# The signs of the leaf run beside the two factorisations and the first twisted part, not beside the second bracketing loop

## The chip, the cores and the metric

One Trainium2 chip, 8 cores, all running the same program on 16 of the 128 batches each. The metric is the device time of the slowest core in microseconds: 704.22 us (median of 3 runs, 703.8 to 704.25) for the kernel before.

## The reference

```
h = relu(layernorm(x)); x = x + gnn(h, adj)           # x: 128 x 120 x 512
# in gnn:
Ln = dinv * (diag(degv) - A) * dinv
_, U = eigh(Ln)                                       # 120 x 120, all eigenvectors, signs as LAPACK's
out = relu(einsum('vn,bvd->bnd', U, h) @ W1 + b1) @ W2 + b2
g_x, theta_x, phi_x = 1x1 convolutions of out (g and phi max-pooled by 2)
y = softmax(theta_x @ phi_x) @ g_x
z = batchnorm(conv(y)) + out
result = einsum('nv,bvd->bnd', U, z) + z
```

## The kernel before

Every core does the whole eigendecomposition by itself and then its 16 batches. The matrix is made tridiagonal in 118 steps (to about 380 us), and beside that VectorE follows the sweeps of a QL iteration on a leaf of 15 rows, from which the signs of the vectors are found. Then VectorE brackets the 120 eigenvalues by counting signs at tried shifts (`bisect`, two loops), computes pivots in runs of 15 (`factors`), a vector by a twisted factorisation (`twisted`), and both once more. The operations of a second chain are issued one after each operation of the first: a generator yields after each operation, and at each yield the other generator issues one. In the kernel before, `late_sweeps` and then `leaf_signs` run beside `bisect`. `leaf_signs` goes to PE and back six times (`turn_sweeps`, `join_sweeps`); PE is in order and has these ahead of the 16 first products of the layer norm, and `spread_sign` among them; those products, their transposes and ScalarE's part of the layer norm need nothing of VectorE.

Of the kernel before, what the change touches and what calls it, by code (L numbers as in the profile page):

```python
# [6 lines left out]

# [2 lines left out]

# [10 lines left out]
N, D, HID, CORES = 120, 512, 128, 8  # L23
# [20 lines left out]
REFINE, LEAF_REFINE = (1, 3), 2  # L44
RUN = 15
# [6 lines left out]
def shape_constants():  # L52

    p = np.arange(P)[:, None]
    n = np.arange(N)[None, :]
    parts = {
        "ident": p == np.arange(P)[None, :],
        "ones": np.ones((P, P)),
        "above": p < n,
        "last": np.broadcast_to(p == N - 1, (P, P)),  # L60
        "index": np.broadcast_to(n, (P, N)),
        "row": p,
        "frac": np.broadcast_to(np.arange(1, TRIED_MOST + 1)[None, :], (P, TRIED_MOST)),
        "spread": p * TRIED_FIRST + np.arange(1, TRIED_FIRST + 1)[None, :],
        "tiny": np.full((P, 1), 1e-30),
    }
    at, col, arrays = {}, 0, []
    for name, v in parts.items():
        at[name] = (col, col + v.shape[1])
        col += v.shape[1]  # L70
        arrays.append(v.astype(np.float32))
    return np.ascontiguousarray(np.concatenate(arrays, 1)), at
# [27 lines left out]
def gnn_block(nc, x, adj, W1, b1, W2, b2, g_w, g_b, th_w, th_b, ph_w, ph_b, wo_w, wo_b,  # L100
              bn_gamma, bn_beta, bn_mean, bn_var, consts, out):
    _, at = shape_constants()
    with ExitStack() as ctx:
        def sb(name, *shape):
            return ctx.enter_context(nc.sbuf_tensor(name, list(shape), F32))
# [4 lines left out]
        def sem(name):  # L110
            return ctx.enter_context(nc.semaphore(name))

        bank = [ctx.enter_context(nc.psum_tensor(f"bank{i}", [P, 512], F32)) for i in range(8)]
# [90 lines left out]
        DD = sb("DD", P, 2, N)  # L204
        NE = sb("NE", P, 2, N)
        ZZ = sb("ZZ", P, RUN + 2, 2 * RUNS, 2)
# [6 lines left out]
        PP = sb("PP", P, RUN + 1, 2 * RUNS)  # L213
        rP = sb("rP", P, RUN + 1, 2 * RUNS)
# [5 lines left out]
        sgn = sb("sgn", P, 128)  # L220
# [47 lines left out]
        s_ls = sem("leaf_sign_ready")  # L268
# [45 lines left out]
        s_tb = sem("leaf_results_turned_and_spread")  # L314
# [113 lines left out]
        def _(dve):  # L428
            ch = Chain(dve, s_v)
            TS, TT, STT = dve.tensor_scalar, dve.tensor_tensor, dve.scalar_tensor_tensor  # L430
# [18 lines left out]
            for zeros in (TR[:, :], XB[:, :, :], LR[:, :], REC[:, :, :], RW[:, :, :], PK[:, :, :], lf[:, :], SB[:, :], F[:, :]):  # L449
# [19 lines left out]
                        op0=ALU.mult, op1=ALU.subtract))  # L469
# [3 lines left out]
                op0=ALU.mult, op1=ALU.mult).then_inc(s_setv, 1)  # L473
# [266 lines left out]
            def factors(a):  # L740


                ch.mark(TS(DD[:, 0, :], a, lam, None, ALU.subtract))
                ch.mark(TS(DD[:, 1, :], a[:, ::-1], lam, None, ALU.subtract))

                def at_(t, i):
                    return t.rearrange("p g (b i) -> p (g b) i", i=RUN)[:, :, i].unsqueeze(2).broadcast_to([P, 2 * RUNS, 2])

                ch.mark(TT(zs_[:, 0, :, :], ZZ[:, 0, :, :], at_(NE, 0), ALU.mult))
                for i in range(RUN):  # L750
                    if i == 0:
                        ch.wait(back=1)
                    else:
                        ch.wait()
                    ch.mark(TT(zt[:, :, :], ZZ[:, i + 1, :, :], at_(DD, i), ALU.mult))
                    if i + 1 < RUN:
                        ch.mark(TT(zs_[:, (i + 1) % 2, :, :], ZZ[:, i + 1, :, :], at_(NE, i + 1), ALU.mult))
                    ch.wait(back=1 if i + 1 < RUN else 0)
                    ch.mark(TT(ZZ[:, i + 2, :, :], zt[:, :, :], zs_[:, i % 2, :, :], ALU.add))
                ch.wait()  # L760

                ends = ZZ[:, RUN:RUN + 2, :, :].rearrange("p i (g b) v -> p i g b v", g=2)
                ch.mark(dve.reciprocal(rr[:, :], ends[:, 0, :, 0, 0]))
                ch.wait()
                ch.mark(STT(out=RR[:, :, 1], in0=rr[:, :], scalar=1e30, in1=ends[:, 1, :, 0, 0], op0=ALU.min, op1=ALU.mult))
                ch.wait()
                for b in range(1, RUNS - 1):
                    ch.mark(TT(ry[:, 0, :, :], ends[:, :, :, b, 0], RR[:, :, b].unsqueeze(1).broadcast_to([P, 2, 2]), ALU.mult))
                    ch.wait()
                    ch.mark(TT(ry[:, 1, :, :], ry[:, 0, :, :], ends[:, :, :, b, 1], ALU.add))  # L770
                    ch.wait()
                    ch.mark(dve.reciprocal(rr[:, :], ry[:, 1, 0, :]))
                    ch.wait()
                    ch.mark(STT(out=RR[:, :, b + 1], in0=rr[:, :], scalar=1e30, in1=ry[:, 1, 1, :], op0=ALU.min, op1=ALU.mult))
                    ch.wait()
                by_run = RR[:, :, :].rearrange("p g b -> p (g b)").unsqueeze(1).broadcast_to([P, RUN + 1, 2 * RUNS])
                ch.link(TT(PP[:, :, :], ZZ[:, 1:RUN + 2, :, 0], by_run, ALU.mult))
                ch.link(STT(out=PP[:, :, :], in0=PP[:, :, :], scalar=0.0, in1=ZZ[:, 1:RUN + 2, :, 1], op0=ALU.add, op1=ALU.add))
                ch.link(TS(rP[:, :, :], PP[:, :, :], 1e-37, None, ALU.add))
                ch.link(dve.reciprocal(rP[:, :, :], rP[:, :, :]))  # L780

                def side(t, g, lo_):
                    return t[:, lo_:lo_ + RUN, g * RUNS:(g + 1) * RUNS].rearrange("p i b -> p b i")

                def run_view(v):
                    return v.rearrange("p (b i) -> p b i", i=RUN)

                up, dn, ru, rd = (ev[:, i, 0:N] for i in range(1, 5))
                for g, q, r in ((0, dn, rd), (1, up[:, ::-1], ru[:, ::-1])):
                    ch.mark(STT(out=run_view(q), in0=side(rP, g, 0), scalar=1e25, in1=side(PP, g, 1), op0=ALU.min, op1=ALU.mult))  # L790
                    ch.mark(STT(out=run_view(r), in0=side(rP, g, 1), scalar=1e25, in1=side(PP, g, 0), op0=ALU.min, op1=ALU.mult))
            def twisted(ch, n, e, an, refine, al, ends_too):

                _, up, dn, ru, rd, z = (ev[:, i, 0:n] for i in range(6))
# [242 lines left out]
            def sweep_part(j):  # L1037

                s, r = divmod(j, 2 * SLOTS)
                for name in SCHEDULE[r // SLOTS][r % SLOTS].split():  # L1040
                    t = s - 1 if name in LATE and r < SLOTS else s
                    if 0 <= t < SWEEPS:
                        leaf_step(name, t)
# [90 lines left out]
            for k in range(STEPS):  # L1134
# [14 lines left out]
                if k > 0:  # L1149
                    ch.mark(STT(out=av[0:m], in0=x_(k - 1, m), scalar=DX[0:m, 1:2], in1=AX_[0:m, 0:1],  # L1150
                                op0=ALU.mult, op1=ALU.subtract, reverse1=True))
# [5 lines left out]
                if k > 0:  # L1157
                    ch.wait(back=1)
                    STT(out=yv[0:m, c], in0=qg[0:m, k - 1:k], scalar=DX[0:m, 0:1], in1=av[0:m],  # L1159
                        op0=ALU.mult, op1=ALU.subtract, reverse1=True).then_inc(s_y, 1)  # L1160
# [16 lines left out]
                if k > 0:  # L1177
# [7 lines left out]
                            op0=ALU.mult, op1=ALU.subtract))  # L1185
# [7 lines left out]
                    op0=ALU.mult, op1=ALU.add).then_inc(s_x, 1)  # L1193
# [4 lines left out]
                            op0=ALU.mult, op1=ALU.subtract))  # L1198
# [13 lines left out]
                    op0=ALU.mult, op1=ALU.add).then_inc(s_qg, 1)  # L1212
                leaf_part(k, 11)

            a, e = T[:, 0:N], T[:, N:2 * N]
# [29 lines left out]
                op0=ALU.mult, op1=ALU.mult).then_inc(s_L, 1)  # L1245


            a, e, an = T[:, 0:N], T[:, N:2 * N], T[:, N + 1:2 * N + 1]
# [7 lines left out]
            def late_sweeps():  # L1256

                for j in range(LATE_FROM):
                    yield
                for j in range((STEPS - SWEEP_AT) * SLOTS, SWEEPS * 2 * SLOTS):  # L1260
                    sweep_part(j)
                    yield
                lc.wait()
                dve.memset(RW[:, 2:6, :], 0.0).then_inc(s_rd, 1)
# [228 lines left out]
                dve.tensor_tensor(lf[:, 500:501], sgnS, fac, ALU.mult).then_inc(s_ls, 1)  # L1493
                yield

            beside = itertools.chain(late_sweeps(), leaf_signs())
            for _ in bisect(ch, 2, N, a, e, an, bank[2][:, 0:1]):
                next(beside, None)
            for _ in beside:
                pass  # L1500
            runs_begin()
            is_low, is_high, centre, quarter, reach_, step_, middle, move, below_ = (bi[:, i:i + 1] for i in range(14, 23))
# [8 lines left out]
            ch.wait()  # L1511
            ch.mark(STT(out=reach_, in0=is_high, scalar=1.0, in1=quarter, op0=ALU.add, op1=ALU.mult))
            ch.mark(STT(out=step_, in0=is_high, scalar=-1.0, in1=quarter, op0=ALU.add, op1=ALU.mult))
            factors(a)
            dve.wait_ge(s_tb, 2)
            dve.tensor_copy(sgn[0:N, 120:121], bank[3][0:N, 0:1]).then_inc(s_ls, 1)

            negative = rP.rearrange("p i b -> p (i b)")[:, 0:N]
            ch.wait()
# [4 lines left out]
            ch.link(TS(below_, below_, row_no, None, ALU.is_le))  # L1524
            ch.link(TS(below_, below_, -2.0, 1.0, ALU.mult, ALU.add))
            ch.mark(STT(out=middle, in0=below_, scalar=step_, in1=centre, op0=ALU.mult, op1=ALU.add))
            for _ in twisted(ch, N, e, an, REFINE[0], DD[:, 0, :], False):
                pass

            ch.link(TT(move, lam, middle, ALU.subtract))  # L1530
            ch.link(TT(below_, move, move, ALU.mult))
            ch.link(STT(out=move, in0=below_, scalar=reach_, in1=move, op0=ALU.is_le, op1=ALU.mult))
            ch.link(TT(lam, move, middle, ALU.add))
            factors(a)
            for _ in twisted(ch, N, e, an, REFINE[1], DD[:, 0, :], False):
                pass
            TS(half, t0, 0.5, None, ALU.mult).then_inc(s_setv, 1)
# [14 lines left out]
            def need(*names):  # L1552
# [72 lines left out]
                op1=ALU.add).then_inc(s_setv, 1)  # L1625
# [830 lines left out]
```

## Time and profile before

| what | value |
|---|---|
| median of 3 runs | 704.22 us |
| the profiled execution, own time | 703.82 us |
| its span on core 5 (the profiled core) | 702.0 us |
| VectorE (DVE) busy | 631.7 us, 90% |
| PE busy | 400.3 us, 57% |
| chain that ended last | DVE 65%, PE 26% |
| second bracketing loop on DVE | 429.7 to 481.9 us |
| first factorisation, first twisted part | 483.3 to 500.0, 501.3 to 512.4 us |
| second factorisation, second twisted part | 513.3 to 529.9, 530.0 to 546.4 us |
| PE's last operation before its idle time, its next one | 500.83 (2.07 long), 546.70 us |
| PE's granted clock, 490 to 560 us | 0.50 to 0.54 |

The span runs from the first to the last instruction of the core; all times of the trace are counted from its start. DVE is VectorE, ACT is ScalarE, POOL is GpSimd. The granted clock is TensorE's, as a share of full speed. Durations of neighbouring operations overlap, since the next one is issued before the last has ended; how far apart operations are is read from their starts.

### The profile page before, as it was taken

The page shows a single profiled execution, that of the slowest core. Times are in us where ns is not written, and L with a number is a line of the kernel's source. Part 1 is how long each engine was busy: PE and PEld are TensorE (multiplying, and loading weights), DVE is VectorE, ACT ScalarE, POOL GpSimd, SP SyncE. Part 2 cuts the span into 40 slices and gives each one's busy share as a digit, 9 for nine tenths or more (in the row PEclk, how much of TensorE's full clock was granted, in tenths as well). Part 3 has the DMA queues.
Part 4 walks back from the last instruction along what each step waited for, and adds up shares of the span by engine and source line. Part 5 has one row for each costly group of instructions (what it writes and reads, how often), then busy time and mean ns, then how long its engine had stood idle before and what let it go on. Part 6 is the DMA issues. An engine that isn't in the chain of part 4 may idle for free.

```text
span 702.0 us, 13951 instructions; the slowest of 8 cores (699.1 to 702.0 us)
## 1 busy us (share of the span) xinstructions
PE 400.3 (57%) x2444; PEld 320.9 (46%) x2444; DVE 631.7 (90%) x4706; ACT 247.8 (35%) x965; POOL 280.4 (40%) x1166
## 2 busy tenths in 40 slices
PE   4999766766554443332235001576100599999995
PEld 3887655655443333221124000464000378777774
DVE  6778999999999999999987999999989688888883
ACT  1222112233333333333332212697100155455542
POOL 1655554666655555555520001233100044444441
PEclk9999999999999999999999999988555599999998
DMA  4000000000000000000000000122000011121221
GB/s 95 1 2 2 0 2 1 2 2 1 3 2 2 1 1 3 2 1 2 2 0 1 1 0 15 56 86 71 0 0 0 0 30 57 56 58 56 61 69 42
DMA packets 9404, 13.87 MB, mean 20 GB/s; under 512 B 2666, under 2 KB 3298, under 8 KB 9315
## 3 DMA queue, kind: packets, MB, share of 16 engines
q1 hardware_dynamic: 9315, 12.97, 6.7%
q14 instruction: 69, 0.57, 0.3%
q8 instruction: 20, 0.33, 0.2%
HBM read 9.03 MB, written 3.93 MB: 18 GB/s over the span
## 4 chain that ended last, share of the span: by engine, by line
DVE 65%; PE 26%; issue 7%; ACT 2%; POOL 1%; POOLq 0%; DVEq 0%; ACTq 0%
PE bank L2315 10%; DVE yv L1159 3%; DVE bank L1150 2%; DVE F L1192 2%; DVE Qs L568 2%; DVE Qs L573 2%; DVE bank L1143 2%; DVE rq L559 2%; DVE bank L1180 2%; PE bank L2380 2%; DVE rq L565 2%; DVE q L1197 2%; DVE qg L1211 2%; DVE lf L930 2%; PE bank L2146 2%
## 5 line engine op out<-in xcount | busy, mean ns | idle before, releaser
L2171 PE MATMUL bank<-F,yv 119*119 119x2 f32 (+58 forms) x236 | 42.8, 250 | 103.8 <-DVE yv L1159 102.4
L1778 ACT ACTIVATE sq<-bank 119x1 f32<-119x1 f32 (+58 forms) x118 | 19.5, 166 | 228.3 <-PE bank L2163 228.3
L2171 PEld LDWEIGHTS bank<-F,yv 119*119 119x119 f32 (+58 forms) x236 | 32.6, 192 | 125.0 <-DVE yv L1159 124.9
L2146 PE MATMUL bank<-C,F 118*118 118x118 f32 (+58 forms) x236 | 53.4, 322 | 40.2 <-DVE F L1187 39.7
L2070 POOL TENSOR_TENSOR prn<-pr,rsum 128x512 f32<-128x512 f32 x32 | 33.2, 1057 | 55.8 <-DVE rsum L1688 55.8
L2146 PEld LDWEIGHTS bank<-C,F 118*118 118x118 f32 (+58 forms) x236 | 32.2, 191 | 49.9 <-DVE F L1187 48.5
L2154 PE MATMUL bank<-C,F 118*118 118x118 f32 (+58 forms) x236 | 51.4, 314 | 0.0
L1977 POOL TENSOR_TENSOR colp<-LQ,RPS 118x1 f32<-118x1 f32 (+58 forms) x117 | 21.9, 187 | 71.7 <-ACT RPS L1740 71.6
L2084 POOL TENSOR_TENSOR outL<-outA,outH 121x512 fp32r<-121x512 f32 x16 | 20.6, 1290 | 71.9 <-DVE outH L440 71.9
L2167 PE MATMUL bank<-F,LQ 119*119 119x1 f32 (+58 forms) x236 | 40.5, 240 | 0.0
L2184 PE MATMUL bank<-C,cols 118*118 118x1 f32 (+58 forms) x234 | 40.3, 240 | 0.1
L1748 ACT ACTIVATE RXS<-bank,qg 118x118 f32<-118x118 f32 (+58 forms) x118 | 35.6, 302 | 12.5 <-DVE qg L1211 11.5
L1965 POOL TENSOR_TENSOR xsb<-SB,F 119x1 f32<-119x1 f32 (+58 forms) x118 | 21.9, 186 | 41.3 <-DVE SB L1165 37.8
L1920 ACT ACTIVATE pr<-bank,nmax 128x256 f32<-128x256 f32 x64 | 29.5, 475 | 24.4 <-DVE nmax L1681 24.4
L2163 PE MATMUL bank<-F 119*119 119x4 f32 (+58 forms) x236 | 36.3, 223 | 2.0 <-DVE F L481 1.0
L2167 PEld LDWEIGHTS bank<-F,LQ 119*119 119x119 f32 (+58 forms) x236 | 37.2, 212 | 0.0
L2154 PEld LDWEIGHTS bank<-C,F 118*118 118x118 f32 (+58 forms) x236 | 36.8, 210 | 0.0
L2163 PEld LDWEIGHTS bank<-F 119*119 119x119 f32 (+58 forms) x236 | 34.3, 197 | 5.3 <-DVE F L481 1.3
L1740 ACT ACTIVATE RPS<-bank,F 118x118 f32<-118x118 f32 (+58 forms) x118 | 36.2, 306 | 0.9 <-PE bank L2146 0.6
L1989 POOL TENSOR_TENSOR LQ<-LQ,RXS 117x117 f32<-117x117 f32 (+58 forms) x118 | 36.1, 306 | 0.7 <-ACT RXS L1748 0.7
L2184 PEld LDWEIGHTS bank<-C,cols 118*118 118x118 f32 (+58 forms) x234 | 35.9, 208 | 0.4
L1980 POOL TENSOR_TENSOR LQ<-LQ,RPS 117x117 f32<-117x117 f32 (+58 forms) x118 | 35.8, 303 | 0.0
(572 smaller groups left out, 1714.5 us busy)
## 6 DMA issues: line engine op xcount, KB each, us to landing
xin<-in_x_dram SPq DMA_DIRECT2D x16, 240.0 KB, 2.9
xres<-in_x_dram SPq DMA_DIRECT2D x16, 240.0 KB, 3.1
out_dram<-res SPq DMA_DIRECT2D x16, 240.0 KB, 2.7
w_sb<-in_L_gnn_W_dram SPq DMA_DIRECT2D x2, 256.0 KB
C<-consts_dram SPq DMA_DIRECT2D x1, 326.0 KB, 4.2
gwb<-in_L_gnn_g_w_dram SPq DMA_DIRECT2D x1, 60.0 KB
thb<-in_L_gnn_th_w_dram SPq DMA_DIRECT2D x1, 60.0 KB
phb<-in_L_gnn_ph_w_dram SPq DMA_DIRECT2D x1, 60.0 KB
```

The lines of the kernel that those rows point to most:

```text
L1740: act.activation(RPS[0:n, k % 2, 0:n], bank[0][0:n, 0:n], ACT.Copy, scale=F[0:n, 3 * k + 3:3 * k + 4]).then_inc(s_rx, 1)
L1748: act.activation(RXS[0:n, k % 2, 0:n], RX[k % 2][0:n, 0:n], ACT.Copy, scale=qg[0:n, k:k + 1]).then_inc(s_rx, 1)
L1980: pool.tensor_tensor(A1[r, r], A1[r, r], RPS[r, par, r], ALU.subtract).then_inc(s_Aq, 1)
L1989: pool.tensor_tensor(A1[r, r], A1[r, r], RXS[r, par, r], ALU.subtract).then_inc(s_A, 1)
L2070: pool.tensor_tensor(prn[:, half_, :], pr[:, half_, :], rsum[:, par, half_].unsqueeze(2).broadcast_to([P, DC // 2, HALF]), ALU.mult).then_ ...
L2146: mm(bank[0][0:n, 0:n], spread(F[0:n, 3 * k + 4:3 * k + 5], n), ident[0:n, 0:n], start=True, stop=True).then_inc(s_row, 1)
L2154: mm(RX[k % 2][0:n, 0:n], spread(F[0:n, 3 * k + 3:3 * k + 4], n), ident[0:n, 0:n], start=True, stop=True).then_inc(s_xrow, 1)
L2163: mm(bank[3][0:m, 0:4], spread(x_k, m), F[0:m, 3 * k:3 * k + 4], start=True, stop=True).then_inc(s_dx, 1)
L2167: mm(bank[7][0:m, 0:1], LQ[0:m, 0:m], x_k, start=True, stop=True).then_inc(s_ax, 1)
L2171: mm(bank[4][0:m, k:k + 129:128], spread(yv[0:m, k:k + 1], m), F[0:m, 3 * k + 2:3 * k + 4], start=True, stop=True).then_inc(s_dy, 1)
L2184: mm(bank[5][0:m, k:k + 1], spread(cols[0:m, k:k + 1] if k >= 1 else LQ[0:m, m - 1:m], m), ident[0:m, m - 1:m], start=True, stop=True).the ...
L2315: l_ = mm(to, a[p], b[q], start=start and i == 0, stop=stop and i == 2)
```

## The change

`factors` becomes a generator that yields after each operation, with its `link` calls written as mark, yield, wait. `bisect` has only the late sweeps beside it. The leaf signs run beside the first `factors`, the first `twisted` and the second `factors`, and the copy of the spread sign moves from behind the first `factors` to behind the second. The program of PE is as it was.

```diff
 def factors(a):
     ch.mark(TS(DD[:, 0, :], a, lam, None, ALU.subtract))
+    yield
     ch.mark(TS(DD[:, 1, :], a[:, ::-1], lam, None, ALU.subtract))
+    yield
 ...
     for i in range(RUN):
 ...
         ch.mark(TT(zt[:, :, :], ZZ[:, i + 1, :, :], at_(DD, i), ALU.mult))
+        yield
         if i + 1 < RUN:
             ch.mark(TT(zs_[:, (i + 1) % 2, :, :], ZZ[:, i + 1, :, :], at_(NE, i + 1), ALU.mult))
+            yield
         ch.wait(back=1 if i + 1 < RUN else 0)
         ch.mark(TT(ZZ[:, i + 2, :, :], zt[:, :, :], zs_[:, i % 2, :, :], ALU.add))
+        yield
 ...
-    ch.link(TT(PP[:, :, :], ZZ[:, 1:RUN + 2, :, 0], by_run, ALU.mult))
+    ch.mark(TT(PP[:, :, :], ZZ[:, 1:RUN + 2, :, 0], by_run, ALU.mult))
+    yield
+    ch.wait()
 ...
-beside = itertools.chain(late_sweeps(), leaf_signs())
-for _ in bisect(ch, 2, N, a, e, an, bank[2][:, 0:1]):
-    next(beside, None)
-for _ in beside:
-    pass
+sweeps, signs = late_sweeps(), leaf_signs()
+
+def run(stage, beside):
+    for _ in stage:
+        next(beside, None)
+
+run(bisect(ch, 2, N, a, e, an, bank[2][:, 0:1]), sweeps)
+for _ in sweeps:
+    pass
 runs_begin()
 ...
-factors(a)
-dve.wait_ge(s_tb, 2)
-dve.tensor_copy(sgn[0:N, 120:121], bank[3][0:N, 0:1]).then_inc(s_ls, 1)
+run(factors(a), signs)
 ...
-for _ in twisted(ch, N, e, an, REFINE[0], DD[:, 0, :], False):
-    pass
+run(twisted(ch, N, e, an, REFINE[0], DD[:, 0, :], False), signs)
 ...
-factors(a)
+run(factors(a), signs)
+for _ in signs:
+    pass
+dve.wait_ge(s_tb, 2)
+dve.tensor_copy(sgn[0:N, 120:121], bank[3][0:N, 0:1]).then_inc(s_ls, 1)
 for _ in twisted(ch, N, e, an, REFINE[1], DD[:, 0, :], False):
     pass
```

## Rows read from the trace of the kernel before

**Rows 1.** Timeline of DVE, second bracketing loop: start us, us, engine, line, operation, out<-in.

```profile
434.74 0.25 DVE L559 RECIPROCAL rq<-Qs 128x16 f32<-128x16 f32 x1
...
455.15 0.23 DVE L559 RECIPROCAL rq<-Qs 128x16 f32<-128x16 f32 x1
...
475.56 0.25 DVE L578 RECIPROCAL rq<-Qs 128x16 f32<-128x16 f32 x1
```

**Rows 2.** Timeline of DVE, first factorisation: its recurrence, links, wide part.

```profile
483.84 0.19 DVE L755 TENSOR_TENSOR zt<-ZZ,DD 128x32 f32<-128x32 f32 x1
...
490.62 0.17 DVE L763 RECIPROCAL rr<-ZZ 128x2 f32<-128x2 f32 x1
...
495.78 0.42 DVE L777 TENSOR_TENSOR PP<-ZZ,RR 128x256 f32<-128x256 f32 x1
```

**Rows 3.** Timeline of PE: first and last of the layer norm's first products.

```profile
446.36 1.21 PE L2230 MATMUL bank<-w_sb,rlT 128*120 128x128 f32 x4
...
487.61 0.60 PE L2235 MATMUL bank<-w_sb,rlT 128*120 128x128 f32 x4
```

More of the change, by code:

```diff
@@ L10 @@
-import itertools
 from contextlib import ExitStack
@@ L763, in factors @@
                 ch.mark(dve.reciprocal(rr[:, :], ends[:, 0, :, 0, 0]))
+                yield
                 ch.wait()
                 ch.mark(STT(out=RR[:, :, 1], in0=rr[:, :], scalar=1e30, in1=ends[:, 1, :, 0, 0], op0=ALU.min, op1=ALU.mult))
+                yield
                 ch.wait()
@@ L768, in factors @@
                     ch.mark(TT(ry[:, 0, :, :], ends[:, :, :, b, 0], RR[:, :, b].unsqueeze(1).broadcast_to([P, 2, 2]), ALU.mult))
+                    yield
                     ch.wait()
                     ch.mark(TT(ry[:, 1, :, :], ry[:, 0, :, :], ends[:, :, :, b, 1], ALU.add))
+                    yield
                     ch.wait()
                     ch.mark(dve.reciprocal(rr[:, :], ry[:, 1, 0, :]))
+                    yield
                     ch.wait()
                     ch.mark(STT(out=RR[:, :, b + 1], in0=rr[:, :], scalar=1e30, in1=ry[:, 1, 1, :], op0=ALU.min, op1=ALU.mult))
+                    yield
                     ch.wait()
                 by_run = RR[:, :, :].rearrange("p g b -> p (g b)").unsqueeze(1).broadcast_to([P, RUN + 1, 2 * RUNS])
-                ch.link(TT(PP[:, :, :], ZZ[:, 1:RUN + 2, :, 0], by_run, ALU.mult))
-                ch.link(STT(out=PP[:, :, :], in0=PP[:, :, :], scalar=0.0, in1=ZZ[:, 1:RUN + 2, :, 1], op0=ALU.add, op1=ALU.add))
-                ch.link(TS(rP[:, :, :], PP[:, :, :], 1e-37, None, ALU.add))
-                ch.link(dve.reciprocal(rP[:, :, :], rP[:, :, :]))
+                ch.mark(TT(PP[:, :, :], ZZ[:, 1:RUN + 2, :, 0], by_run, ALU.mult))
+                yield
+                ch.wait()
+                ch.mark(STT(out=PP[:, :, :], in0=PP[:, :, :], scalar=0.0, in1=ZZ[:, 1:RUN + 2, :, 1], op0=ALU.add, op1=ALU.add))
+                yield
+                ch.wait()
+                ch.mark(TS(rP[:, :, :], PP[:, :, :], 1e-37, None, ALU.add))
+                yield
+                ch.wait()
+                ch.mark(dve.reciprocal(rP[:, :, :], rP[:, :, :]))
+                yield
+                ch.wait()
                 def side(t, g, lo_):
@@ L790, in factors @@
                     ch.mark(STT(out=run_view(q), in0=side(rP, g, 0), scalar=1e25, in1=side(PP, g, 1), op0=ALU.min, op1=ALU.mult))
+                    yield
                     ch.mark(STT(out=run_view(r), in0=side(rP, g, 1), scalar=1e25, in1=side(PP, g, 0), op0=ALU.min, op1=ALU.mult))
+                    yield
             def twisted(ch, n, e, an, refine, al, ends_too):
```

## The prediction

> VectorE bounds the change's stretch: it is the releaser of almost everything and hardly idles. Today the 91 slots of the leaf signs (83 operations) ride in the second bracketing loop. There a round of four operations takes 20.41 / 35 = 0.583 us alone, but with the leaf signs only 22 rounds fit into the same 20.41 us, so they cost 13 x 0.583 = 7.6 us, 0.09 us an operation [rows 1]. That cost leaves the loop.
>
> It comes back smaller in the first factorisation, which has 81 yields. Its recurrence of 15 steps takes 6.78 us, 0.45 a step for three issues of 0.11 us and a gap of 0.11 [rows 2]. About 37 leaf operations fall here; at 0.09 each, less the gaps that they fill, I expect 2.2 us. The 26 links after it take 5.16 us, 0.20 each, for operations that could be issued 0.07 us apart [rows 2]; leaf operations hide there and in the large operations behind, about 0.3 us. Independent operations at both ends and the ten slots in the twisted part add 0.9 us. The five round trips to PE fit worse into faster slots: 1.0 us. Sum: -7.6 + 4.4 = -3.2 us.
>
> PE is in order, so the layer norm's products now wait for the joins, until about 487 us instead of 446. They take 42 us [rows 3] and end near 529; the folding behind takes about 8 us more, to 537, while the second twisted part ends near 543. So they stay off the path, with some 6 us in hand. PE is then idle again before it is needed, so I expect its clock at half there, as now; were it kept, some 2 us would come on top.
>
> The strongest way to a slower time is that this in-hand time is not there: if the layer norm and the folding ran 12 us longer, beside VectorE's wide operations, PE would start the vectors at 549, and the kernel would take 706.5 us.
>
> I predict 701.0 us, range 698.8 to 702.6; faster by over 0.2% 0.86, within 0.2% 0.08, slower 0.06.

## The result, and the profile after

| | before | after |
|---|---|---|
| median | 704.24 us (703.8 to 704.84, 4 runs) | 700.89 us (700.63 to 701.58, 4 runs) |
| ratio to before | | 0.9952, 95% interval 0.9939 to 0.9964 |
| profiled execution, own time | 703.82 us | 700.8 us |
| its span | 702.0 us (core 5) | 699.0 us (core 6) |

The kernel is 3.35 us (0.48%) faster; 701.0 us was forecast, in a range of 698.8 to 702.6. The two profiled executions, from which all that follows is read, lie 3.0 us apart. These are the head of the page after, its busy time by engine, and its rows of VectorE and of TensorE's clock, in 40 slices of the span:

```profile
span 699.0 us, 13951 instructions; the slowest of 8 cores (696.5 to 699.0 us)
...
PE 400.2 (57%) x2444; PEld 320.5 (46%) x2444; DVE 630.2 (90%) x4706; ACT 247.9 (35%) x965; POOL 283.0 (40%) x1166
...
DVE  6778999999999999999997999999989588888883
...
PEclk9999999999999999999999999999995599999997
```

The engines do the same instructions for nearly the same busy time (DVE 631.7 us before). What changed is how far apart they start, which only the timeline shows. First more rows of the timeline of DVE before: the first leaf operation, and the starts of the first factorisation, the first twisted part, the second factorisation, the second twisted part, and the end of that one.

```profile
434.35 0.17 DVE L1269 COPY sgn<-T 128x7 f32<-128x7 f32 x1
...
483.34 0.28 DVE L743 TENSOR_SCALAR DD<-T,bi 128x120 f32<-128x120 f32 x1
...
500.03 0.22 DVE L1520 TENSOR_SCALAR rP<-ev 128x120 f32<-128x120 f32 x1
...
513.27 0.28 DVE L743 TENSOR_SCALAR DD<-T,bi 128x120 f32<-128x120 f32 x1
...
529.96 0.28 DVE L806 TENSOR_TENSOR ev<-ev 128x120 f32<-128x120 f32 x1
...
546.40 0.15 DVE L1537 TENSOR_SCALAR bi<-bi 128x1 f32<-128x1 f32 x1
```

The timeline of DVE after answers to these and to [rows 1] and [rows 2]. It has the end of the bracketing loop, the starts of the first factorisation, of its recurrence (15 steps, each needing the last), of its links (26 small operations, each waiting for the one before) and of its wide part, the start of the first twisted part, the last leaf operation, the starts of the second factorisation and the second twisted part, and the end of that one:

```profile
467.61 0.25 DVE L577 RECIPROCAL rq<-Qs 128x16 f32<-128x16 f32 x1
...
475.30 0.27 DVE L742 TENSOR_SCALAR DD<-T,bi 128x120 f32<-128x120 f32 x1
...
475.90 0.19 DVE L757 TENSOR_TENSOR zt<-ZZ,DD 128x32 f32<-128x32 f32 x1
...
486.01 0.17 DVE L768 RECIPROCAL rr<-ZZ 128x2 f32<-128x2 f32 x1
...
491.58 0.42 DVE L788 TENSOR_TENSOR PP<-ZZ,RR 128x256 f32<-128x256 f32 x1
...
496.13 0.22 DVE L1544 TENSOR_SCALAR rP<-ev 128x120 f32<-128x120 f32 x1
...
500.40 0.14 DVE L1514 TENSOR_TENSOR lf<-RW,lf 1x1 f32<-1x1 f32 x1
...
508.26 0.28 DVE L742 TENSOR_SCALAR DD<-T,bi 128x120 f32<-128x120 f32 x1
...
525.02 0.28 DVE L827 TENSOR_TENSOR ev<-ev 128x120 f32<-128x120 f32 x1
...
543.19 0.15 DVE L1564 TENSOR_SCALAR bi<-bi 128x1 f32<-128x1 f32 x1
```

Measured from one such mark to the next, in both traces, the account is, in us:

| stretch on DVE | before | after | difference |
|---|---|---|---|
| up to the start of the first factorisation (L743, now L742) | 483.34 | 475.30 | -8.04 |
| recurrence of the first factorisation, its first operations included | 7.28 | 10.71 | +3.43 |
| its links | 5.16 | 5.57 | +0.41 |
| its wide part | 4.25 | 4.55 | +0.30 |
| first twisted part, with the operations around it | 13.24 | 12.13 | -1.11 |
| second factorisation | 16.69 | 16.76 | +0.07 |
| second twisted part | 16.44 | 18.17 | +1.73 |
| sum | | | -3.21 |

The last leaf operation starts at 500.40 us, in the first twisted part: none is left for the second factorisation. Of the 83, 41 ran up to the end of the recurrence, 24 beside the links, 8 beside the wide part and 10 in the twisted part.

The rows of the twisted parts are mostly not the leaf signs' cost. The weights of the later layers are folded together, first on PE, then on ScalarE (the folding, below). GpSimd then splits the folded weights (w2L, fwL), and the VectorE operations beside that split are slow. Before, the layer norm's products were over at 488.21 us, and PE began the folding at 500.12 us, released by VectorE's copy of the spread sign (the last leaf sign, which PE spreads over all rows). The change moves this copy behind the second factorisation, and the products to 531.56 us; so the split falls into the second twisted part. These are the timelines of POOL and of DVE in the kernel before (in the first twisted part), and then in the one after (in the second):

```profile
505.44 1.51 POOL L2058 TENSOR_TENSOR w2L<-w_sb,w2H 128x512 fp32r<-128x512 f32 x1 [18.32 <-ACT id L1880]
...
505.93 1.16 DVE L857 TENSOR_TENSOR XB<-ev 128x120 f32<-128x120 f32 x1
507.12 0.69 DVE L860 TENSOR_TENSOR XB<-XB,ev 128x120 f32<-128x120 f32 x1
```

```profile
537.39 1.29 POOL L2085 TENSOR_TENSOR w2L<-w_sb,w2H 128x512 fp32r<-128x512 f32 x1 [8.09 <-ACT id L1907]
...
537.54 1.28 DVE L893 TENSOR_TENSOR XB<-XB 128x120 f32<-128x120 f32 x1
538.74 0.80 DVE L895 TENSOR_TENSOR XB<-XB 128x120 f32<-128x120 f32 x1
```

DVE's operations of this size take 0.28 us elsewhere. The collision costs 1.28 us before (L857 and L866 start 1.92 us apart; the same two lines, L878 and L887 after, start 0.64 us apart) and 1.73 us after (18.17 less 16.44), a net 0.45 us against the change.

PE's timeline after, from the last join of the sweeps over the first and the last of the layer norm's first products, as in [rows 3], to the first operation on the vectors:

```profile
486.96 0.23 PE L2287 MATMUL bank<-C,PC 15*1 15x15 f32 x3
487.12 1.21 PE L2257 MATMUL bank<-w_sb,rlT 128*120 128x128 f32 x4
...
530.50 1.06 PE L2262 MATMUL bank<-w_sb,rlT 128*120 128x128 f32 x4
...
543.50 0.43 PE L2326 MATMUL bank<-C,ev 120*120 120x120 f32 x1 [8.63 <-DVE bi L1564]
```

The products moved by 40.8 us, and yet PE is idle for 8.63 us before the vectors, released by DVE: they stay off the path.

### The profile page after: what moved, and what is told of

Same layout as the page of the kernel before. It is cut to its first block, busy times and chain, and to the rows that moved or that the text cites. A ratio compares the mean times of both kernels' runs of the same rounds, so it can differ in the third digit from the quotient of the medians.

```text
span 699.0 us, 13951 instructions; the slowest of 8 cores (696.5 to 699.0 us)
## 1 busy us (share of the span) xinstructions
PE 400.2 (57%) x2444; PEld 320.5 (46%) x2444; DVE 630.2 (90%) x4706; ACT 247.9 (35%) x965; POOL 283.0 (40%) x1166
## 4 chain that ended last, share of the span: by engine, by line
DVE 64%; PE 26%; issue 6%; ACT 2%; POOL 1%; DMA 1%; POOLq 0%; DVEq 0%; SPq 0%; ACTq 0%
PE bank L2342 10%; DVE yv L1180 3%; DVE bank L1171 2%; DVE F L1213 2%; DVE Qs L567 2%; DVE Qs L572 2%; DVE rq L558 2%; DVE bank L1164 2%; DVE bank L1201 2%; PE bank L2407 2%; DVE rq L564 2%; DVE q L1218 2%; DVE qg L1232 2%; DVE lf L951 2%; PE bank L2173 2%
```

## The experiments

Two theories stood against each other. A: the gain is the cheaper place of the leaf signs on VectorE; the late layer norm adds nothing. B: a good part of the gain comes with the layer norm's late products (a quieter bracketing loop, PE later at full clock). For the price of a place on VectorE there was a rival too, C: a leaf operation costs much the same wherever it stands. The first four experiments ran on one chip and are compared with 28 runs of before there (median 704.3 us); the last two ran on another, with 7 runs of before (704.68 us).

### The products late, the signs where they were (e1_products_late_only)

```diff
 # the kernel before
                 ch.mark(dve.reciprocal(rr[:, :], ends[:, 0, :, 0, 0]))
+                dve.memset(hmark[:, :], 0.0).then_inc(s_hold, 1)
 ...
             factors(a)
-            dve.wait_ge(s_tb, 2)
-            dve.tensor_copy(sgn[0:N, 120:121], bank[3][0:N, 0:1]).then_inc(s_ls, 1)
 ...                                        # the two lines again behind the second factors(a)
             pe.wait_ge(s_w1, 1)
+            pe.wait_ge(s_hold, 1)
             first_begin(0, 0)
```

> The leaf signs stay beside the second bracketing loop, as before; only the layer norm's first products are held on PE until VectorE starts the links of the first factorisation (a 1-element memset there releases them, at about 490.7 us), and the copy of the spread sign stands behind the second factorisation, as in the change. So this has the late layer norm without the moved signs. Theory A (the gain is the cheaper place of the leaf signs on VectorE, and the late layer norm only costs): the bracketing loop's rounds with leaf signs stay at 0.93 us, the wide GpSimd split of the folded weights falls into the second twisted part and costs VectorE about 1.7 us instead of 1.3 in the first one; 704.4 to 705.2 us. Rival B (a good part of the 3.35 us comes from what left the loop with the products: ScalarE, GpSimd and the DMA queues quiet beside it, and PE later at full clock, its mean granted clock is 0.97 in place of 0.94): 701.5 to 703 us.

Measured: 704.36 us (703.68 to 705.08, 10 runs), ratio 0.9997 (0.998 to 1.0013). Its PE timeline shows the last join, the first product held back, and the vectors; then two rows of DVE in the second twisted part:

```profile
446.05 0.23 PE L2263 MATMUL bank<-C,PC 15*1 15x15 f32 x3
490.62 1.18 PE L2233 MATMUL bank<-w_sb,rlT 128*120 128x128 f32 x4 [44.34 <-issue]
...
546.78 0.43 PE L2303 MATMUL bank<-C,ev 120*120 120x120 f32 x1 [9.64 <-DVE bi L1540]
```

```profile
539.86 1.28 DVE L899 TENSOR_TENSOR XB<-ev,XB 128x120 f32<-128x120 f32 x1
541.17 0.69 DVE L902 TENSOR_TENSOR XB<-XB,ev 128x120 f32<-128x120 f32 x1
```

The products are as late as in the change, and the mean granted clocks of the cores are 0.971 to 0.978, against 0.937 to 0.946 before; the time does not move. The collision with the split has moved too, with the copy of the spread sign. The median is 0.04 us below what A expected and over 1 us above what B did: B falls.

### The signs late, the products where they were (e2_signs_late_only)

```diff
 # the changed kernel
-            turn_sweeps()
             transposes(0, 0)
             transposes(1, 1)
-            join_sweeps()
             pe.wait_ge(s_w1, 1)
 ...
-                if k == 4:
-                    spread_sign()
+            turn_sweeps()
+            join_sweeps()
+            spread_sign()
             pe.wait_ge(s_ls, 2)
```

> The changed kernel with PE's order changed: the layer norm's first products come ahead of the joins of the sweeps and of the spread of the sign, so they run beside the bracketing loop as before, while the leaf signs run beside the first factorisation. This has the moved signs without the late layer norm. The folding of the weights still comes behind them, at about 525 us. Theory A: the saving stays, 8.0 us in the loop against 4.3 us behind it, and the round trips to PE cost the same or a little less since PE comes from work at full clock: 700.3 to 701.2 us. Rival B: the part of the gain that came with the products goes back, 702 to 703.5 us.

Measured: 703.25 us (701.96 to 704.25, 10 runs), ratio 0.9977 (0.996 to 0.9994). This is outside what theory A expected and inside what B did. The trace names another cause; PE's timeline first, then DVE's:

```profile
479.36 0.60 PE L2262 MATMUL bank<-w_sb,rlT 128*120 128x128 f32 x4
...
480.07 0.42 PE L2274 MATMUL bank<-RW,C 1*15 1x147 f32 x2
```

```profile
480.53 0.24 DVE L1329 COPY PO<-bank 15x96 f32<-15x96 f32 x1 [1.95 <-PE bank L2274]
```

PE was on its last product when the leaf signs made their first trip. VectorE stood still for 1.95 us where it stands 0.33 us in the changed kernel, and its recurrence took 12.36 us in place of 10.71. I had not seen this in the order that I wrote. The profiled execution took 701.96 us, 1.2 us more than the changed kernel's; the others, up to 704.25 us, have no trace here, and how late PE was in them is not known. The run did not settle the question; the fifth does.

### The signs beside the links and not beside the recurrence (e3_signs_beside_links_early_products)

```diff
 # the kernel of the experiment above
-            def run(stage, beside):
-                for _ in stage:
-                    next(beside, None)
+            def run(stage, beside, alone=0):
+                for i, _ in enumerate(stage):
+                    if i >= alone:
+                        next(beside, None)
 ...
-            run(factors(a), signs)             # both
+            run(factors(a), signs, 47)         # both
```

> As the kernel with the products first on PE, but the leaf signs skip the first 47 yields of each factorisation (the recurrence of 15 steps): they run beside the links and wide operations of the first one, the first twisted part, and the same parts of the second. It takes the leaf signs away from the recurrence, where the two traces say that they cost 3.4 us. Theory A (a leaf operation costs next to nothing where VectorE waits for its own result, 0.41 us for 26 links, and the greater part of its own time in the recurrence, where only one gap of 0.11 us in 0.45 is free): the 3.4 us go, the round trips and the slots of the links and the twisted part cost some 1.5 us: 698.3 to 699.6 us. Rival C (each leaf operation costs much the same wherever it stands, and the saving is that of its 83 operations being shorter beside small operations): within 0.5 us of the kernel with the products first, 700.3 to 701.5 us.

Measured: 699.29 us (698.7 to 699.98, 7 runs), ratio 0.9921 (0.9898 to 0.9944). DVE's timeline has the start of the links with the first leaf operation, the start of the wide part and its end:

```profile
482.71 0.17 DVE L768 RECIPROCAL rr<-ZZ 128x2 f32<-128x2 f32 x1
482.79 0.15 DVE L1290 COPY sgn<-T 128x7 f32<-128x7 f32 x1
482.91 0.17 DVE L771 SCALAR_TENSOR_TENSOR RR<-rr,ZZ 128x2 f32<-128x2 f32 x1
...
488.54 0.42 DVE L788 TENSOR_TENSOR PP<-ZZ,RR 128x256 f32<-128x256 f32 x1
...
493.02 0.20 DVE L1545 TENSOR_SCALAR rP<-ev 128x120 f32<-128x120 f32 x1
```

The recurrence takes 7.31 us again, in place of 10.71. The 26 links take 5.83 us with leaf operations and 5.16 without: a leaf operation starts 0.08 us after a link, in time in which the next link would wait for the last one's result. The first twisted part takes 13.91 us, 1.95 more than its 11.96 alone (before's 13.24 less the collision's 1.28), and the rest of the signs cost nothing in the second factorisation (16.72 us against 16.69). So the price of a leaf operation depends on where it stands: C falls.

### The same with the products late (e4_signs_beside_links_late_products)

```diff
 # the changed kernel, with alone=0 in run() as above
-            run(factors(a), signs)             # both
+            run(factors(a), signs, 47)         # both
```

> The changed kernel, PE's order as it is there, with only this: the leaf signs skip the first 47 yields of each factorisation. On VectorE the same saving as in the kernel with the products first and the recurrence free. But the joins, and so the layer norm's products behind them on PE, start some 6 us later (about 493.5 us); with 45 us for them and 7 for the folding, PE could start the turning of the vectors at about 544 us, while VectorE has them at 541 to 542. Theory A (PE's order leaves the changed kernel about 6 us in hand, between the last folded tile on ScalarE, 537.3, and the end of the second twisted part, 543.4): the end is now set by PE's chain, 1.5 to 3 us slower than with the products first, 700.5 to 702 us. Rival (the late products leave room enough, PE's order plays no part): as with the products first, 698.3 to 699.6 us.

Measured: 708.6 us (705.69 to 709.8, 10 runs), ratio 1.0047 (1.0027 to 1.0067): slower than before, and 9.3 us slower than with the products first. The direction is A's, the size is far off. PE's timeline, then DVE's behind the second twisted part:

```profile
499.19 1.21 PE L2258 MATMUL bank<-w_sb,rlT 128*120 128x128 f32 x4
...
514.06 0.60 PE L2263 MATMUL bank<-w_sb,rlT 128*120 128x128 f32 x4
517.77 0.36 PE L2295 MATMUL bank<-lf,C 1*120 1x1 f32 x2 [3.11 <-DVE lf L1514]
...
548.91 0.45 PE L2327 MATMUL bank<-C,ev 120*120 120x120 f32 x1 [2.50 <-ACT id L1908]
```

```profile
542.00 0.17 DVE L1617 TENSOR_SCALAR sgn<-sgn 128x7 f32<-128x7 f32 x1
548.98 0.16 DVE L1619 RECIPROCAL sx<-bi 128x1 f32<-128x1 f32 x1 [6.82 <-ACT bi L1912]
```

I had taken the joins to end 6 us later; they end 12.1 us later (499.19 against 487.12): the leaf signs start 6.9 us later, and the trips now lie beside wide operations, so that before three of its four repeated joins PE waits 3.02, 2.63 and 1.29 us for VectorE, where it waits 0.89 to 0.92 us in the changed kernel. The spread of the sign then holds PE for another 3.11 us, which adds nothing in the end: ScalarE's folding ends at 548.86 us, 11.5 us later than in the changed kernel, and VectorE, done with its own part at 542.2, waits 6.82 us for it. The profiled execution took 706.45 us; the rest of the way to the median has no trace. With the leaf signs in this place, PE's order alone decides whether the kernel gains or loses.

### The signs late, the products early, without the wait (e5_signs_late_products_early_no_wait), and the changed kernel again (e6_changed_kernel_again)

```diff
 # the kernel with the signs late and the products first
             for k in range(BATCH):
 ...
+                if k == 12:
+                    turn_sweeps()
+                    join_sweeps()
 ...
-            turn_sweeps()
-            join_sweeps()
             spread_sign()
```

> The last kernel with early products lost time at one place that its trace shows: PE was still on the layer norm's last products when the leaf signs made their first trip, and VectorE waited 1.95 us for it where it waits 0.33 us in the changed kernel. Here the joins of the sweeps stand on PE behind the 14th of the 16 first products instead of behind the last, so PE waits for them with the other products done beside the bracketing loop; the rest is as in that kernel. Theory A (the place of the layer norm's products gives nothing by itself, only that wait made the difference): the wait is 0.3 us again and the time is that of the changed kernel, 700.4 to 701.4 us, with PE's mean granted clock at 0.94. Rival B (part of the change's gain hangs on the products being late, with the clock at 0.97): it stays at 702 to 703.3 us.

> The changed kernel as it is, beside the one with early products on the same chip, so that the two are compared there. Every theory expects 700.9 us, 700.4 to 701.4; theory A expects the two within 0.4 us of each other, rival B this one faster by 1.2 us or more.

Measured, on one chip: 700.69 us (700.58 to 701.01, 4 runs), ratio 0.9947 (0.993 to 0.9964), and the changed kernel 700.8 us (700.57 to 701.28, 4 runs), ratio 0.9948 (0.9933 to 0.9963). This is the first trip in DVE's timeline of the former:

```profile
478.93 0.25 DVE L1329 COPY PO<-bank 15x96 f32<-15x96 f32 x1 [0.30 <-PE bank L2274]
```

And these are the start of its folding on PE, and its split on GpSimd:

```profile
525.02 0.57 PE L2317 MATMUL bank<-C,gwb 128*121 128x128 f32 x1 [23.87 <-DVE sgn L1561]
```

```profile
530.33 1.34 POOL L2085 TENSOR_TENSOR w2L<-w_sb,w2H 128x512 fp32r<-128x512 f32 x1 [51.16 <-ACT id L1907]
```

With the products beside the bracketing loop, all but the last two, and mean granted clocks of 0.930 to 0.939, the kernel takes the same time as with them late, at 0.964 to 0.976. The whole gain is in the place of the leaf signs. The split falls into the second twisted part here too (18.14 us, in place of 16.44 before), though the layer norm is done early: the folding waited 23.87 us on PE for the copy of the spread sign. So the copy's new place alone is enough to move the collision.

## Why the prediction was right

The forecast was 701.0 us, the result 700.89. The main cause of the gain is that 83 small operations of the leaf signs, most of them dependent on earlier ones, were moved on VectorE from a bracketing loop whose operations start 0.12 to 0.17 us apart, where they cost about 8.0 us, to a factorisation and a twisted part, where they cost 4.4. In the factorisation's recurrence they are little cheaper: 41 of them added 3.43 us, 0.084 each, against 0.097 in the loop. The gain is in the other 42, which added 0.95 us together, and 24 of these, beside links that wait for their own results, only 0.41 us. Term by term:

- What leaves the bracketing loop, forecast 7.6 us: VectorE reaches the first factorisation 8.04 us earlier. The forecast counted from a row at 434.74 us, 0.4 us behind the first leaf operation (434.35), and so read the cost short by that much.
- What comes back, forecast 4.4 us: the recurrence grew by 3.43 us (forecast: 2.2 for its leaf operations, 1.0 for the trips, in which the leaf signs go to PE and wait for its answer, and a share of the 0.9 us for independent operations; the trace gives their sum, not each), the links by 0.41, the wide part by 0.30, the first twisted part by 0.17 (once the collision below is taken out), the second factorisation by 0.07. The sum is 4.38 us.
- Where the operations are cheap, forecast as the links: with the leaf signs taken out of the recurrence and left beside the links, the twisted part and the second factorisation, and PE's products ahead of its joins, the kernel took 699.29 us, 1.6 us less than the changed one, and its recurrence was back at 7.31 us from 10.71. Beside the wide part and the twisted part they are not free: its first twisted part took 1.95 us more than alone.
- That the products of the layer norm move to about 487 us and end near 529, and the folding of the weights behind them near 537, off the path: the products began at 487.12 and ended at 531.56, 44.4 us in place of 42, and the folding took 5.8 us in place of 8. The two misses cancel: it was over at 537.3, 6.2 us before PE began the vectors (6 forecast). That the products' move itself gives and costs nothing was shown from both sides: with the products held back, the copy of the spread sign behind the second factorisation and the leaf signs left in the loop, 704.36 us against 704.3; with the signs moved and all but the last two products left early, 700.69 us against the changed kernel's 700.8. With all 16 ahead of the leaf signs' work on PE it took 703.25 us; in its trace, of a 701.96 us execution, VectorE waited 1.95 us for PE at its first trip in place of 0.33.
- TensorE's clock when it is next needed, forecast at half: it is at half (1.2 GHz, granted 0.50) from 526 to 559 us. The reason given, that PE is idle again before it is needed, is not what this trace shows: the clock fell from 1.00 to 0.50 between 525 and 526 us, while PE was still on the last products. In a second profile of the changed kernel it fell only behind PE's last operation (0.62 from 533 to 535 us, then 0.50). Both were at half when the vectors began. The mean granted clock rose from 0.94 to 0.97; the kernel with the moved signs and the early products had 0.93 to 0.94 and took the same time as the changed one, so this rise bought nothing.
- The strongest way to a slower time, 706.5 us if the products and the folding ended 12 us later: with the leaf signs taken out of the recurrence and PE's order as in the change, PE's part of the leaf signs ended 12.1 us later and the folding 11.5. VectorE waited 6.82 us for the folding, and PE began the vectors at 548.91 us (549 forecast). The median was 708.6 us (the profiled execution took 706.45), so the way was real and its price a little low.

One term was missing. GpSimd's split of the folded weights moved from the first twisted part to the second, and it holds up VectorE in both: 1.28 us before, 1.73 after. It moved because the folding waits for the copy of the spread sign (VectorE's last operation for the leaf signs, once PE has spread their result over all rows), which the change puts behind the second factorisation, and now for the late products too: with the signs moved and the products early, the copy alone released it, and the split still stood in the second twisted part, at 530.33 us. The 0.45 us that this cost and the 0.4 us that the loop gave beyond the forecast cancel; the hit to 0.1 us is partly luck.

## What to carry to other kernels

When small dependent work has to ride on an engine's own chain, put it beside the part whose operations start farther apart than they are issued; the difference of starts in the timeline shows it, and the busy share (90% before and after) does not. A gap behind every operation, as between the links, took the second chain for 0.017 us an operation; one gap of 0.11 us in every three operations, as in the recurrence, for 0.084. Before moving it, list the in-order engines that it speaks to, and what waits for its last result: what is queued behind it there moves with it. With the leaf signs beside the links, the kernel took 699.29 us with PE's products ahead of the leaf signs' work on PE and 708.6 us with them behind it. Idle time in hand is used up by trips that get longer in the new place, so count them there.

## What the runs showed of the hardware

- On VectorE, links of 2 to 4 elements a partition, each waiting for the last, started 0.20 us apart at 0.16 to 0.17 us each; with leaf operations between them the 26 took 5.57 us in place of 5.16 (0.41 us for 24 leaf operations, 0.017 each). In the bracketing loop an extra operation cost about 0.10 us (8.04 / 83). The Trainium skill ("VectorE: DVE Perf Modes", "The DRAIN you can't avoid") measured that eight copies took the same time with a semaphore after each as with one at the end. No run here takes the waits out of the links, so this is not repeated; but three operations of 16 elements a partition that do not wait for each other start 0.08 us apart before (481.05, 481.13 and 481.21 us), at 0.17 us each, and what the waits leave open takes a second chain almost free. The Trainium skill ("VectorE: DVE Perf Modes", "Rules for kernel authors") advises to reduce the count of operations rather than the semaphores; here VectorE had 4706 instructions before and after, and the time fell by 3.35 us all the same.
- Beside two GpSimd operations that read SBUF (1.29 and 0.76 us), VectorE's operations with two SBUF inputs took 1.28 and 0.80 us in place of 0.28. By the Trainium skill ("SBUF — State Buffer", "Who interferes with whom") a VectorE operation with two SBUF inputs contends with a GpSimd operation that reads SBUF, and the order of issue decides who blocks. The traces agree: in both kernels, each of the two VectorE operations started behind a GpSimd operation (by 0.10 to 0.49 us) and ended 0.14 us behind the end of it.
- A wait on the path can hang on another engine's order: in the kernel with all of PE's products ahead of the leaf signs' work on PE, the last product ended at 479.96 us and the first trip was asked for at about 478.1. VectorE stood for 1.95 us, 1.6 more than in the changed kernel.
- The mean granted clock of TensorE was no measure of a gain here: 0.93 to 0.94 and 0.96 to 0.98 went with the same time (700.69 and 700.8 us).
